# Keys stored as three parts in rows of 6528 keys, and the search for the 32nd score unrolled

**Profile.** One profiled execution on the slowest core, in us unless ns is written; L12 is line 12 of the kernel. 1 busy time (PEld: TensorE's weight loads), 2 busy tenths in 40 slices (PEclk: granted clock), 3 DMA queues, 4 the chain that ended last, 5 costly groups with the idle time before them and its releaser, 6 DMA issues. The chain is left out here.

```text
span 9100.0 us, 105883 instructions
## 1 busy us (share of the span) xinstructions
PE 5934.6 (65%) x35333; PEld 1798.9 (20%) x35333; DVE 7073.8 (78%) x14504; ACT 4930.2 (54%) x5960; POOL 663.5 (7%) x323
## 2 busy tenths in 40 slices
PE   0435888864888854444244477767777776588887
PEld 0111111120111111111011011114444443111113
DVE  0449999638999748899988799986766674999963
ACT  0112777821777844444244499984544443277782
POOL 0000000000000000000000000005433342000000
PEclk9766999985999965555555699998888887699998
DMA  0440000021000000000000100000000001000001
GB/s 25 148 149 18 15 4 13 1 66 42 7 10 15 1 19 10 9 8 8 4 8 8 44 15 15 3 12 15 13 13 13 13 8 30 24 15 2 15 1 42
DMA packets 152746, 200.72 MB, mean 22 GB/s; under 512 B 12689, under 2 KB 134845, under 8 KB 150838
## 3 DMA queue, kind: packets, MB, share of 16 engines
q1 hardware_dynamic: 152182, 193.97, 7.6%
HBM read 130.67 MB, written 68.28 MB: 22 GB/s over the span
## 5 line engine op out<-in xcount | busy, mean ns | idle before, releaser
L1043 DVE TENSOR_REDUCE a_partial<-a_row 128x1 f32<-128x494 f32 x4992 | 3022.3, 665 | 192.6 <-PE a_row L923 125.9
L1009 ACT ACTIVATE a_prob<-a_score 128x1024 f32<-128x1024 f32 x2448 | 2360.6, 1021 | 605.3 <-PE a_score L936 605.1
L923 PE MATMUL a_row<-a_kg,a_qn 54*128 54x494 bf16 x4992 | 1027.4, 408 | 741.6 <-DVE a_partial L1043 659.9
L541 ACT COPY m_rows<-m_score 128x1536 f32<-128x1536 f32 (+1 forms) x640 | 760.8, 1250 | 1030.1 <-PE m_score L520 913.1
L602 DVE MAX8 m_cand<-m_rows 128x8 f32<-128x192 f32 x4352 | 1221.9, 344 | 103.7 <-issue 55.8
L948 PE MATMUL a_acc<-a_prob,a_v_all 128*9 128x512 f32 x9792 | 1282.6, 596 | 1.7 <-ACT a_prob L1009 1.4
L520 PE MATMUL m_score<-m_kb,m_qb 54*128 54x512 bf16 (+1 forms) x1664 | 766.0, 608 | 315.7 <-ACT m_rows L541 244.9
L816 DVE SCALAR_TENSOR_TENSOR a_prob<-a_score,a_prob 128x1024 f32<-128x1024 f32 x816 | 924.5, 1211 | 36.4 <-ACT a_prob L792 36.4
L792 ACT ACTIVATE a_prob<-a_score,a_lower 128x1024 f32<-128x1024 f32 x816 | 865.9, 1111 | 66.0 <-PE a_score L735 14.7
L936 PE MATMUL a_score<-a_qb,a_kg 54*128 54x512 bf16 x4896 | 760.6, 379 | 34.7 <-ACT a_prob L1009 20.7
L923 PEld LDWEIGHTS a_row<-a_kg,a_qn 54*128 54x128 bf16 x4992 | 242.1, 94 | 2336.1 <-DVE a_partial L1043 2231.2
(11 more groups left out here) (314 smaller groups left out, 6030.7 us busy)
## 6 DMA issues: line engine op xcount, KB each, us to landing
a_kg<-kst SPq DMA_DIRECT2D x64, 688.5 KB
kst<-kv_parts SPq DMA_DIRECT2D x68, 576.0 KB, 5.9
vst<-kv_va SPq DMA_DIRECT2D x68, 216.0 KB, 4.2
a_v_all<-vst SPq DMA_DIRECT2D x4, 3672.0 KB, 24.4
e_cb<-comb SPq DMA_DIRECT2D x25, 512.0 KB
m_kb<-kst SPq DMA_DIRECT2D x16, 688.5 KB
qst<-q_parts SPq DMA_DIRECT2D x4, 1536.0 KB
a_qn<-qst SPq DMA_DIRECT2D x96, 54.0 KB
```

Of the source, the lines that this page charges most:

```text
L541: act.copy(rows[i][:, c * CH:c * CH + n], score[(i * NCH + c) % 2][:, 0:n]).then_inc(copied, 1)
L923: pe.matmul(row[(use + half) % 3][:, 0:CW], qn[u % 2][rows, pair, i * P:(i + 1) * P], kg[u // NQC % 2][rows, pair, c * CW:(c + 1) * CW], s ...
L1009: act.activation(prob[tile % PROBS][:, pair, :, :], score[use % 2][:, :, :], ACT.Exp).then_inc(slot_out, 1)
L1043: dve.tensor_reduce(partial[:, u % 2, 2 * item + half, c:c + 1], row[use % 3][:, 0:CW], AX, ALU.max).then_inc(reduced, 1)
```

**Starting point.**

| what | value |
|---|---|
| kernel time, median of 3 | 9104.57 us |
| profiled execution: its own time | 9101.82 us |
| profiled execution: span in the trace | 9100.0 us |
| VectorE, TensorE, ScalarE, GpSimd busy | 78%, 65%, 54%, 7% of the span |
| DMA, mean | 22 GB/s, 152,746 packets, 200.72 MB |
| granted TensorE clock, mean | 0.811 of full speed |

**Computes.**

```python
# x: (1, 1024, 128), ctx: (1, 6404, 128), 16 heads of 8, per layer l
q = layernorm(x) @ Wq + bq
k = ctx @ Wk + bk;  v = ctx @ Wv + bv
scores = scale * q @ k^T            # per head, (1024, 6404)
# layers 0, 1, 3: masked, then softmax over all keys
# layer 2: only the 32 largest scores of a row are kept (top_k), softmax over these
x = x + tanh(g_xattn[l]) * (softmax(scores) @ v @ Wo + bo)
x = x + tanh(g_ffn[l]) * ffn_l(layernorm(x))
```

**Modification.** The mask rows stay in a small array `kmask`; `mask_rows` and its copies into `kst` go, and its arithmetic stands at the end of VectorE's part of `context_keys_values`. `kst` holds the three parts of each key once, per layer and head in rows of 6528 keys. Every load of a head's keys is four DMAs, three of which read the parts that a product needs and so repeat rows, and one the mask rows. Keys and values are made in 13 blocks of up to 512 keys, written out without loops; TensorE reads the context directly; the column of ones of the values is written by GpSimd. The parts of the queries are also stored once in SBUF and repeated by six DMAs. In `row_threshold` VectorE's loop is written out for all 128 units, and the semaphore increments after its waits (`settle`) go.

```diff
-K_PARTS = (0, 1, 2, 0, 1, 0)
-Q_PARTS = (0, 0, 0, 1, 1, 2)
+PARTS = 3
+KROWS = PARTS * HD
+PRODUCTS = ((0, 3), (1, 2), (2, 1))
...
-def mask_rows(nc, mask0, mask1, mask3, padneg, kmask, kst):
...
-            for layer in range(LAYERS):
-                for i in range(6):
-                    sp.dma_start(kst[layer, :, :, AUX + i, :], kmask[layer, i].rearrange(
-                        "(b c) -> b c", c=BK).unsqueeze(1).to_broadcast([NB, H, BK])).then_inc(copied, 16)
...
+def load_key_rows(sp, dst, kst_h, kmask_l, sem):
+    row = 0
+    for _, n in PRODUCTS:
+        sp.dma_start(dst[row:row + n * HD, :],
+                     kst_h.rearrange("(d s) c -> d s c", s=PARTS)[:, 0:n, :]).then_inc(sem, 16)
+        row += n * HD
+    sp.dma_start(dst[AUX:ROWS, :], kmask_l).then_inc(sem, 16)
...
# context_keys_values, sync
+            for b in range(NCB):
+                par, n = b % 2, width(b)
+                sp.wait_ge(low_ready, b + 1)
+                for layer in range(LAYERS):
+                    sp.dma_start(kst[layer, :, :, b * CB:b * CB + n].rearrange("h (d s) c -> (h d) s c", s=PARTS),
+                                 parts[par][:, layer, :, 0:n]).then_inc(keys_stored[par], 16)
+                sp.wait_ge(values_out, b * 4 + tiles(b))
+                sp.wait_ge(ones_ready, b + 1)
+                for layer in range(LAYERS):
+                    sp.dma_start(vst[layer, :, b * 4:b * 4 + tiles(b), :, :],
+                                 va[par][:, 0:tiles(b), layer, :, :]).then_inc(values_stored[par], 16)
-                sp.wait_ge(keys_stored[1 - par], KEY_STORES * (i + 1))
-                sp.sem_inc(parts_free, 1)
-                sp.wait_ge(values_stored[1 - par], VALUE_STORES * (i + 1))
-                sp.sem_inc(va_free, 1)
...
# context_keys_values, vector
-                dve.tensor_copy(parts[par][:, :, 3, :], parts[par][:, :, 0, :])
-                dve.tensor_copy(parts[par][:, :, 5, :], parts[par][:, :, 0, :])
...
-                dve.tensor_copy(parts[par][:, :, 4, :], parts[par][:, :, 1, :])
...
-                for t in range(TB):
-                    for layer in range(LAYERS):
-                        dve.scalar_tensor_tensor(
-                            out=va[par][:, layer, t, :, 0:HD],
...
+                for t in range(tiles(b)):
+                    dve.wait_ge(values_done, b * 4 + t + 1)
+                    dve.scalar_tensor_tensor(
+                        out=va[par][:, t, :, :, 0:HD].rearrange("p l h d -> p (l h) d"),
...
# row_threshold, vector
-            tile_maxima(0, 0, None)
-            with dve.Fori(0, UNITS // 4 - 1) as u4:
-                for i in range(1, 5):
-                    tile_maxima(u4 * 4 + i, i, u4 * 2 + (i - 1) // 2)
-            for unit in range(UNITS - 3, UNITS):
-                tile_maxima(unit, unit % 4, (unit - 1) // 2)
+            for unit in range(UNITS):
+                tile_maxima(unit, unit % 4, (unit - 1) // 2 if unit else None)
...
-    kst = nc.dram_tensor("kst", (LAYERS, NB, H, HROWS, BK), BF16, kind="Internal").ap()
+    kst = nc.dram_tensor("kst", (LAYERS, H, KROWS, KPAD), BF16, kind="Internal").ap()
```

More of the change, by code:

```diff
@@ L24 @@
 KPAD = KT * P
[L25 to L28, removed]
 LAYERS = 4
-K_PARTS = (0, 1, 2, 0, 1, 0)
-Q_PARTS = (0, 0, 0, 1, 1, 2)
-NPROD = len(K_PARTS)
-AUX = NPROD * HD
+PARTS = 3
+KROWS = PARTS * HD
+PRODUCTS = ((0, 3), (1, 2), (2, 1))
+AUX = sum(n for _, n in PRODUCTS) * HD
 ROWS = AUX + 6
@@ L133, in _, with context_keys_values @@
             sp.wait_ge(stored, 16)
-def mask_rows(nc, mask0, mask1, mask3, padneg, kmask, kst):
+def load_key_rows(sp, dst, kst_h, kmask_l, sem):
[5 more added lines that the diff above has]
+    sp.dma_start(dst[AUX:ROWS, :], kmask_l).then_inc(sem, 16)
+KEY_LOADS = 16 * (len(PRODUCTS) + 1)
+def context_keys_values(nc, a, kmask, kst, vst):
+    CB = 4 * P
+    NCB = -(-KPAD // CB)
@@ L139, in mask_rows @@
     with ExitStack() as ctx:
-        m = Memory(nc, ctx, "mask")
-        m0, m1 = m.sb("m0", [KT, P], I32), m.sb("m1", [KT, P], I32)
-        m3 = m.sb("m3", [KT, P], I32)
+        m = Memory(nc, ctx, "kv")
+        m0, m1, mk3 = (m.sb(n, [KT, P], I32) for n in ("m0", "m1", "mk3"))
         add = m.sb("add", [KT, LAYERS, P])
-        mid, low = m.sb("mid", [KT, LAYERS, P]), m.sb("low", [KT, LAYERS, P])
-        rows = m.sb("rows", [KT, LAYERS, 6, P], BF16)
-        loaded, step, rows_ready = m.sem("loaded"), m.sem("step"), m.sem("rows_ready")
@@ L147, in mask_rows @@
-        rows_stored, copied = m.sem("rows_stored"), m.sem("copied")
+        amid, alow = m.sb("amid", [KT, LAYERS, P]), m.sb("alow", [KT, LAYERS, P])
+        arows = m.sb("arows", [KT, LAYERS, 6, P], BF16)
+        c_all = m.sb("c_all", [P, KPAD])
+        wk_sb, wv_sb = m.sb("wk", [P, LAYERS, D]), m.sb("wv", [P, LAYERS, D])
+        bk_sb, bv_sb = m.sb("bk", [P, LAYERS]), m.sb("bv", [P, LAYERS, D])
+        valid, valid3, m3, keep3 = (m.sb("valid", [P, KT]), m.sb("valid3", [P, KT]),
+                                    m.sb("m3", [P, KT], I32), m.sb("keep3", [P, KT]))
@@ new lines, in context_keys_values @@
+        kf, rest = ([m.sb(f"{n}{i}", [P, LAYERS, CB]) for i in range(2)] for n in ("kf", "rest"))
+        parts = [m.sb(f"parts{i}", [P, LAYERS, PARTS, CB], BF16) for i in range(2)]
+        va = [m.sb(f"va{i}", [P, 4, LAYERS, H, VW]) for i in range(2)]
+        kps = [m.ps(f"kps{i}", [P, CB]) for i in range(LAYERS)]
+        vps = [m.ps(f"vps{i}", [P, LAYERS, D]) for i in range(4)]
+        masks_loaded, weights_loaded, valid_loaded = (m.sem("masks_loaded"), m.sem("weights_loaded"),
+                                                      m.sem("valid_loaded"))
@@ new lines, in context_keys_values @@
+        ctx_loaded = [m.sem(f"ctx_loaded{i}") for i in range(NCB)]
+        step, rows_ready, rows_stored, keep_ready, valid_ready = (
+            m.sem("step"), m.sem("rows_ready"), m.sem("rows_stored"), m.sem("keep_ready"), m.sem("valid_ready"))
+        keys_done, keys_out, values_done, values_out = (m.sem("keys_done"), m.sem("keys_out"), m.sem("values_done"),
+                                                        m.sem("values_out"))
+        rest_ready, mid_ready, low_ready, ones_ready = (m.sem("rest_ready"), m.sem("mid_ready"), m.sem("low_ready"),
+                                                        m.sem("ones_ready"))
@@ L148, in mask_rows, with width, tiles @@
+        keys_stored, values_stored = ([m.sem(f"{n}_stored{i}") for i in range(2)] for n in ("keys", "values"))
         block = ctx.enter_context(nc.Block())
+        def width(b):
+            return min(CB, KPAD - b * CB)
+        def tiles(b):
+            return width(b) // P
         @block.sync
         def _(sp):
-            sp.dma_start(m0[:, :], mask0.rearrange("(t p) -> t p", p=P)).then_inc(loaded, 16)
-            sp.dma_start(m1[:, :], mask1.rearrange("(t p) -> t p", p=P)).then_inc(loaded, 16)
@@ L154, in _ @@
-            sp.dma_start(m3[:, :], mask3.rearrange("(t p) -> t p", p=P)).then_inc(loaded, 16)
-            sp.dma_start(add[:, 2, :], padneg.rearrange("(t p) -> t p", p=P)).then_inc(loaded, 16)
+            for layer in range(LAYERS):
+                sp.dma_start(wk_sb[:, layer, :], a[f"wk{layer}"]).then_inc(weights_loaded, 16)
+            for b in range(2):
+                cols = slice(b * CB, b * CB + width(b))
+                sp.dma_start(c_all[:, cols], a["ctxT"][:, cols]).then_inc(ctx_loaded[b], 16)
@@ new lines, in _ @@
+            for layer in range(LAYERS):
+                sp.dma_start(bk_sb[:, layer:layer + 1], a[f"bk{layer}"].unsqueeze(1)).then_inc(weights_loaded, 16)
+                sp.dma_start(wv_sb[:, layer, :], a[f"wv{layer}"]).then_inc(weights_loaded, 16)
+                sp.dma_start(bv_sb[:, layer, :], a[f"bv{layer}"].partition_broadcast(P)).then_inc(weights_loaded, 16)
+            sp.dma_start(valid[:, :], a["valid"]).then_inc(valid_loaded, 16)
+            sp.dma_start(m3[:, :], a["mask3t"]).then_inc(valid_loaded, 16)
@@ new lines, in _ @@
+            sp.dma_start(m0[:, :], a["mask0"].rearrange("(t p) -> t p", p=P)).then_inc(masks_loaded, 16)
+            sp.dma_start(m1[:, :], a["mask1"].rearrange("(t p) -> t p", p=P)).then_inc(masks_loaded, 16)
+            sp.dma_start(mk3[:, :], a["mask3"].rearrange("(t p) -> t p", p=P)).then_inc(masks_loaded, 16)
+            sp.dma_start(add[:, 2, :], a["padneg"].rearrange("(t p) -> t p", p=P)).then_inc(masks_loaded, 16)
+            for b in range(2, NCB):
+                cols = slice(b * CB, b * CB + width(b))
+                sp.dma_start(c_all[:, cols], a["ctxT"][:, cols]).then_inc(ctx_loaded[b], 16)
@@ L158, in _ @@
                 sp.dma_start(kmask[layer].rearrange("r (t c) -> t r c", c=P),
-                             rows[:, layer, :, :]).then_inc(rows_stored, 16)
+                             arows[:, layer, :, :]).then_inc(rows_stored, 16)
             sp.wait_ge(rows_stored, 16 * LAYERS)
-            for layer in range(LAYERS):
-                for i in range(6):
```

(214 more changed lines are left out.)

6 lines of the change are left out of this document (removed).

**After the run.** The edit saved 6.1% of the run time.

The kernel after takes 8551.98 us (median of 4 runs, 8550.4 to 8554.2) against 9105.43 us beside it: a ratio of 0.9393, 95% interval 0.938 to 0.9406, or 553 us less.

What follows compares the result with a forecast made beforehand. The prediction took a 625 us serial prefix to be bounded by SyncE and its transfers, and layer 2's search by VectorE. Sum: 9105 - 410 - 65 + 20 = 8650 us, range 8545 to 8750.

Steps and rivals of the forecast that it cites:

- the start of the kernel: Before layer 0's queries: the serial prefix making keys and values ends near 215 us instead of 625, saving 410 us.
- layer 2's search: VectorE is the limit in layer 2's search; unrolling its loop saves about 65 us.
- The copies of mask rows: Before the key stage: SyncE spends 204.13 us on 24 copies of mask rows, which the change drops.
- the way in which the prediction held a slower time possible: Key stores: short rows as slow as mask copies, 112 us a block, kernel about 9,935 us; chance of slower 0.03.
- A block of keys: Key stage: old blocks take 20.9 us, mostly issue and round trip; new ones 13 us, about 170 us for 13.
- the ends of the stage: Around the key blocks in the prefix: first loads, masks and landing take 45 us.
- the loop's returns: VectorE's loop in layer 2's search: unrolling removes pauses read as the loop's return, 55.8 us.
- pauses at the branch: Layer 2's search: the branch stays, but unrolling removes perhaps a fifth of the 74.2 us after it.
- The costs: Attention layers: six query stores instead of one and four loads a head cost perhaps 5 us a layer, 20 in all.

**Why the prediction was right, and where its terms were off.**

The prediction was 8650 us; 8552 us were measured. Its direction and mechanism were right, and each gain was larger than forecast: 410 us were expected from the start of the kernel and 458 came, 65 us from layer 2's search and 111 came. The main cause is the start. Before, layer 0 began at 625 us; after, it begins at 167 us, which is 458 of the 553 us. Of these, 233 us are the stage that wrote and copied the mask rows, which is gone, and 225 us the shorter making of keys and values. That the time fell inside the range of 8545 to 8750 us was close: both gains were forecast 46 to 48 us too small, and 8552 us lies 7 us above the lower end.

**The copies of mask rows.** The step was that 204 us of copies stand alone in front of everything and vanish. That held: with the copies dropped alone the old kernel took 8878 us instead of 9105, 226 us less. What the prediction did not see is why they took so long. About one DMA engine carried them: the DMA share was 0.07 of sixteen engines while they ran, and with heads (16) instead of blocks (17) as the outermost dimension the same copies took 15.7 us instead of 204, the kernel 8913 us. The Trainium skill, DMA: Bandwidth & Descriptors, section "Why a DMA increments its semaphore by 16 and not by 1", says that a DMA uses the largest number of engines up to 16 that divides the slowest dimension of both sides, which is 1 for 17 and 16 for 16; the trace agrees, with 0.07 and 0.91. This also disposes of the way in which the prediction held a slower time possible, many short rows leaving at the pace of those copies: that pace belonged to one engine, not to short rows, and a new block follows the last after 9.1 us, not 112.

**A block of keys.** The step was that the old block of 20.9 us is mostly a round trip, not transfers, and that the new block takes 13 us. The first half held: over the old blocks the DMA engines were busy 0.47 of the time, while ScalarE waited 246 of 313 us for SyncE to hand over key buffers; handing them over before SyncE's value stores, with nothing else changed, brought the old block to 14.8 us and the kernel to 9022 us. The second half is the term that was mis-sized. The new block takes 9.1 us, so 13 blocks cost 119 us and not 170; the ends of the stage, estimated at 45 us, took 167.2 - 119 = 48. The price of 13 us was drawn from a load of four heads, issued in 11.5 us; the block's stores, of nearly as many packets, were issued in 7.1 us (3.06 + 4.05). In the old trace the stretch with those loads moved 169 GB/s at a DMA share of 0.68, while the new blocks move 294 GB/s at 0.93. The new blocks run close to the limit of their transfers: storing the keys twice brought the share to full and added 57 us. So of the 225 us by which the key stage itself became shorter (from 239.6 to 625.1 us before, 7.1 to 167.2 us after), storing three parts instead of six accounts for about 51 to 57 us, measured with the new structure (51 at layer 0's start, 57 at the end). The earlier hand-over alone is 83 us in the old structure. The two are not additive, and the rest is not isolated: larger blocks, fewer VectorE instructions and blocks written out without a loop were not run alone.

**The search of layer 2.** The step was that unrolling removes the loop's returns, read as the 55.8 us of idle time that the trace calls issue, and a fifth of the 74.2 us of pauses at the branch that follows every second unit. These terms make 71 us, not the 65 of the sum. The search became 111 us shorter. The misreading was of the row: the loop returned every 52.7 us and VectorE stood still for about 3 us each time, but 11 of the 30 pauses were put down to ScalarE, because the first instruction after the return also waits for a copy of ScalarE's; in the return that was followed up this copy had been done for 10 us. All returns together are 89.7 us. Of the remaining 22, about 5 lie before the first maxima, where the queries are made with fewer copies (30.0 us from the query weights instead of 34.8), and 3 at the branch, not 15; the rest were not isolated. With loop and semaphore increments put back the new kernel took 8678 us instead of 8552, with the increments alone 8554; it is the loop. The Trainium skill, Runtime: NRT & Kernel Launch, section "Instruction fetch mechanics", says that a taken branch whose target lies outside the fetched window stalls until the target is fetched; the pauses of about 3 us at the returns would fit it, and no run here shows the fetch itself.

**The costs.** Twenty us were set aside for the loads in four parts and the query stores. About 18 us came, most of them in one place: attention after layer 2's search became 13.8 us longer (973.6 to 987.4 us). There TensorE's first wait for keys grew from 26.4 to 34.1 us, a wait of 8.8 us for values is new, and VectorE's waits for ScalarE's exponentials grew by 13.9 us:

```profile
DVE a_prob L816 <- ACT a_prob L792: 36.4, 9, 30.2
```

```profile
DVE a_prob L782 <- ACT a_prob L758: 50.3, 10, 37.9
```

The first row is of the kernel before (5140 to 6115 us), the second of the kernel after (4574 to 5562 us). In the old kernel with only the mask rows loaded apart, this stretch stayed at 973.6 us, so that part of the new load isn't the cause; which of the others is was not tried.

**What to carry to other kernels.**

Look at the DMA share beside a slow transfer before pricing it by packets: a share near one sixteenth, as the 0.07 here, can mean one engine, and another outermost dimension may give back most of the time without any other edit. In a loop, sum all pauses that recur with the loop's period, whatever the trace names as their releaser. Where a stage's engines and transfers are all far from busy, as in the old blocks (DMA share 0.47), look for a release that stands behind unrelated work in an in-order queue.

**What the hardware showed unexpectedly.**

One DMA of 272 rows of 768 bytes took 8.5 us at a DMA share of 0.07, about one engine; 24 of them at a share of 0.91 took 15.7 us, 0.65 us each. Stores of rows of 1 KB and 576 bytes ran at 294 GB/s, and at 327 GB/s with the rows of 1 KB stored twice. A return of VectorE's loop of four units cost about 3 us each time, while the pause at the branch after every second unit, which stayed and has the read of its count in it, was 71.1 / 63 = 1.1 us.
